# Upper block triangle of a similarity with column sums on VectorE, and two jobs moved to ScalarE

### Which function is being tuned?

```python
x = x + layernorm(attn(layernorm(x)))
x = x + layernorm(ffn(layernorm(x)))

def attn(data, W1, b1, W2):
    normed = data * rsqrt(maximum(sum(data * data, -1), 1e-12))
    sim = einsum('bnd,bmd->bnm', normed, normed)
    counter = sum(relu(sim), -1, keepdims=True)
    counter = softplus(counter @ W1 + b1)
    return concatenate([data, counter], -1) @ W2

def ffn(x, ...):                       # 128 -> 512 -> 512 -> 512 -> 128
    h = silu(x @ w1 * s1) * (x @ w2 * s2)
    h = gelu(h @ h1 * s_h1)
    h = gelu(h @ h2 * s_h2)
    return h @ w3 * s_w3
```

### Which lines change?

Of the similarity only the blocks on and above the diagonal are computed: row block i covers columns from 128*i on. ScalarE's row sums then cover that part, and Relu's output of row blocks 0 to 6 is added up on VectorE in `acc` (block 0 is written there directly, `column_sums` adds six more per batch). `counter` adds the column sums by further fp32 matmuls with a matrix of ones. `weights_rest` moves from a VectorE reduction to a ScalarE copy with a running sum. `norm2` of groups 2 and 3 moves from GpSimd to ScalarE, with a small shift that GpSimd prepares. The orders of all engines' programs are new; among others all four softplus evaluations stand ahead of the first silu, so that one load of ScalarE's function table is gone. Two matmuls are added to the warm-up.

```diff
 NR = BG * GT
+    COL_ADDS = NR - 2
...
+        acc = sb("acc", [P, B, BW])
...
-            def norm2(g):
+            def shift(g):
+                s = step(nc.gpsimd.tensor_scalar(neg_mean[:, 2, g], mv[:, 2, g, :, 0], -1.0, 0.0,
+                                                 ALU.mult, ALU.add))
                 pool.wait_ge(rstd_ready[2], g + 1)
-                normalise(2, g, x1[:, g], nrm[:, g], rstd[:, 1, g], range(GT), norm2_pool)
+                pool.wait_ge(pool_step, s)
+                nc.gpsimd.tensor_tensor(shift2[:, g], neg_mean[:, 2, g], rstd[:, 1, g],
+                                        ALU.mult).then_inc(shift2_ready, 1)
...
+                    if i >= 3:
+                        act.wait_ge(col_added, COL_ADDS * b + i - 2)
+                    elif i and b:
+                        act.wait_ge(col_added, COL_ADDS * b)
                     pair = ps_up[:, 2 * (n % 2):2 * (n % 2) + 2].rearrange("p a n -> p (a n)")
-                    nc.scalar.activation(relu_sink[:, n % 2], pair, ACT.Relu,
+                    dst = relu_sink[:, n % 2] if i else acc[:, b]
+                    nc.scalar.activation(dst[:, i * P:], pair[:, i * P:], ACT.Relu,
                                          accum_out=rows[:, b, i:i + 1]).then_inc(relu_done, 1)
...
+            def weights_rest(i):
+                c, w = parts[i]
+                loaded = [s for c0, c1, s in blocks if c0 <= c < c1][0]
+                act.wait_ge(loaded, 16)
+                nc.scalar.activation(w_lo[:, c:c + w], wf[:].bitcast(U16)[:, 2 * c:2 * (c + w):2], ACT.Copy,
+                                     accum_out=lo_most[:, i:i + 1]).then_inc(rest_done, 1)
+            def norm2(g):
+                act.wait_ge(shift2_ready, g - BG + 1)
+                for t in range(GT):
+                    ins = nc.scalar.activation(nrm[:, g, t], x1[:, g, t], ACT.Identity, bias=shift2[:, g, t:t + 1],
+                                               scale=rstd[:, 1, g, t:t + 1])
+                ins.then_inc(norm2_act, 1)
...
             relu_sums(0, [4])
             relu_sums(0, [5])
+            n_high(2)
             z_size(0)
-            n_high(2)
-            n_high(3)
             nc.scalar.preload_act_table_set("natural_log_exp_and_others")
             softplus_exp(0)
             relu_sums(0, [6])
+            n_high(3)
             z_positive(0)
+            softplus_ln(0)
...
+            relu_sums(1, [6])
+            weights_scaled(1)
+            relu_sums(1, [7])
             z_size(2)
-            relu_sums(1, [6])
             softplus_exp(2)
-            relu_sums(1, [7])
+            softplus_ln(2)
+            z_positive(2)
             a_high(0)
-            softplus_ln(2)
+            z_size(3)
+            softplus_exp(3)
+            softplus_ln(3)
             nc.scalar.preload_act_table_set("silu_and_others")
             silu(0, [0])
-            z_positive(2)
             silu(0, [1])
+            z_positive(3)
+            up_hi(0, 0)
+            silu(0, [2])
+            weights_high(2)
             a_high(1)
-            silu(0, [2])
-            up_hi(0, 0)
+            silu(0, [3])
+            weights_scaled(2)
+            silu(1, [0])
             up_hi(0, 1)
-            silu(0, [3])
-            z_size(3)
-            silu(1, [0])
             up_hi(0, 2)
+            up_hi(0, 3)
             silu(1, [1])
-            up_hi(0, 3)
-            z_positive(3)
...
-            nc.scalar.preload_act_table_set("natural_log_exp_and_others")
-            softplus_exp(3)
-            softplus_ln(3)
             nc.scalar.preload_act_table_set("gelu_and_others")
...
             gelu(1, 0, [1])
+            norm2(2)
             gelu(1, 0, [2])
             gelu(1, 0, [3])
             a_high(2)
+            norm2(3)
...
-                if n >= 2 and h == 0:
+                if n >= 2 and (h == 0 or i >= GT):
                     pe.wait_ge(relu_done, n - 1)
                 pe.wait_ge(n_lo_ready, BG * b + max(h, i // GT) + 1)
+                first = max(i * P, h * GW)
                 r = slice(b * BW + i * P, b * BW + (i + 1) * P)
-                c = slice(b * BW + h * GW, b * BW + (h + 1) * GW)
-                dst = ps_up[:, 2 * (n % 2) + h]
+                c = slice(b * BW + first, b * BW + (h + 1) * GW)
+                dst = ps_up[:, 2 * (n % 2) + h, first - h * GW:]
                 nc.tensor.matmul(dst, n_hi[:, r], n_hi[:, c], start=True, stop=False)
                 nc.tensor.matmul(dst, n_hi[:, r], n_lo[:, c], start=False, stop=False)
                 mm = nc.tensor.matmul(dst, n_lo[:, r], n_hi[:, c], start=False, stop=True)
@@ -665,7 +702,8 @@
             def similarity(b, rs):
                 for i in rs:
-                    sim_half(b, i, 0)
+                    if i < GT:
+                        sim_half(b, i, 0)
                     sim_half(b, i, 1)
...
+                pe.wait_ge(ones_set, 1)
                 pe.wait_ge(relu_done, (g + 1) * GT)
+                pe.wait_ge(col_added, COL_ADDS * b + (COL_ADDS if i else GT - 1))
                 for t in range(GT):
                     j = i * GT + t
-                    mm = nc.tensor.matmul(ps_row[:, i, t * P:(t + 1) * P],
-                                          rows[:, b, j:j + 1].to_broadcast([P, P]), ident[:], start=True, stop=True)
+                    o = ps_row[:, i, t * P:(t + 1) * P]
+                    mm = nc.tensor.matmul(o, rows[:, b, j:j + 1].to_broadcast([P, P]), ident[:], start=True,
+                                          stop=(j == 0))
+                    if j:
+                        mm = nc.tensor.matmul(o, ones[:], acc[:, b, j * P:(j + 1) * P], start=False, stop=True)
                 mm.then_inc(count_ready, 1)
...
+            def column_sums(b, i):
+                n = b * NR + i
+                dve.wait_ge(relu_done, n + 1)
+                if i > 1:
+                    dve.wait_ge(col_added, COL_ADDS * b + i - 1)
+                c = slice((i + 1) * P, BW)
+                nc.vector.tensor_tensor(acc[:, b, c], acc[:, b, c], relu_sink[:, n % 2, c],
+                                        ALU.add).then_inc(col_added, 1)
...
-            def weights_rest(i):
-                c, w = parts[i]
-                loaded = [s for c0, c1, s in blocks if c0 <= c < c1][0]
-                dve.wait_ge(loaded, 16)
-                s = step(nc.vector.tensor_reduce(lo_most[:, i:i + 1], wf[:].bitcast(U16)[:, 2 * c:2 * (c + w):2],
-                                                 AX.X, ALU.max))
-                if i == len(parts) - 1:
-                    dve.wait_ge(vec_step, s)
-                    nc.vector.tensor_reduce(lo_any[:], lo_most[:], AX.X, ALU.max).then_inc(lo_any_ready, 1)
             def flag_out():
                 dve.wait_ge(lo_all_ready, 1)
-                nc.vector.tensor_copy(flag[:], ps_row[0:1, 1, 0:1]).then_inc(flag_ready, 1)
+                nc.vector.tensor_reduce(flag[:], ps_row[0:1, 1, 0:len(parts)], AX.X, ALU.add).then_inc(flag_ready, 1)
...
-            weights_rest(3)
-            weights_rest(0)
+            columns()
+            column_sums(0, 4)
+            column_sums(0, 5)
+            weights_low(0)
             attn_weights_low()
-            weights_rest(1)
-            weights_rest(2)
-            weights_rest(4)
             n_low(2)
             n_low(3)
-            weights_rest(5)
-            weights_low(0)
+            softplus_sum(0)
             scale_data(0)
-            flag_out()
-            softplus_sum(0)
+            column_sums(0, 6)
             softplus_low(0)
             scale_data(1)
             attn_out(0)
+            attn_moments(0)
+            flag_out()
```

More of the change, by code:

```diff
@@ L86, in build @@
         lo_most = sb("lo_most", [P, 6])
-        lo_any = sb("lo_any", [P, 1])
         flag = sb("flag", [1, 1])
@@ L106, in build @@
         neg_mean = sb("neg_mean", [P, 4, G, GT])
+        shift2 = sb("shift2", [P, G, GT])
         n_hi = sb("n_hi", [P, G * GW], F16)
@@ L154, in build @@
         norm2_vec = sem("norm2_vec")
-        norm2_pool = sem("norm2_pool")
+        norm2_act = sem("norm2_act")
+        shift2_ready = sem("shift2_ready")
         norm3_ready = sem("norm3_ready")
@@ L164, in build @@
         relu_done = sem("relu_done")
+        col_added = sem("col_added")
         count_ready = sem("count_ready")
@@ L186, in build @@
         w_lo_ready = sem("w_lo_ready")
-        lo_any_ready = sem("lo_any_ready")
+        rest_done = sem("rest_done")
         lo_all_ready = sem("lo_all_ready")
@@ L368, in _ @@
             pool.wait_ge(pool_step, step(nc.gpsimd.memset(neg_half[:], -0.5)))
+            n_rows(2)
             row_length(0)
-            n_rows(2)
+            row_length(1)
             n_rows(3)
-            row_length(1)
+            softplus_hi(0)
             weights_high(0)
-            softplus_hi(0)
             weights_high(1)
-            weights_high(2)
-            row_length(2)
-            softplus_hi(1)
             rstd_pow(1, 0)
```

(156 more changed lines are left out.)

23 lines of the change are left out of this document (12 added, 11 removed).

### What did one profiled run look like?

The page is one execution under the profiler, slowest core; times in us unless marked ns, Lnnn a source line. Parts: engine busy times, 40 slices in busy tenths (PEclk is TensorE's granted clock), DMA queues, the critical chain, the costliest instruction groups (busy, mean ns, idle before and its releaser), DMA issues.

```text
span 139.3 us, 2320 instructions
## 1 busy us (share of the span) xinstructions
PE 119.8 (86%) x722; PEld 60.7 (44%) x722; DVE 110.7 (79%) x348; ACT 107.5 (77%) x173; POOL 47.0 (34%) x72
## 2 busy tenths in 40 slices
PE   6958999889956989899999994999989999999600
PEld 2333376545524523544444433645533444464500
DVE  0989999587998889899999995698518877459790
ACT  3137999999997999997777698599999777773700
POOL 2000591197273002400338995000000034997100
PEclk9999999999999999999999999999999999999985
DMA  5999200000000000000000000000000000021202
GB/s 165 277 308 386 74 0 0 5 0 2 0 0 5 0 0 0 0 2 5 0 0 2 0 0 0 0 5 0 0 5 5 0 0 0 0 80 75 75 5 80
DMA packets 3758, 5.43 MB, mean 39 GB/s; under 512 B 416, under 2 KB 1824, under 8 KB 3744
## 3 DMA queue, kind: packets, MB, share of 16 engines
q1 hardware_dynamic: 3744, 5.25, 11.2%
HBM read 4.20 MB, written 1.05 MB: 38 GB/s over the span
## 4 chain that ended last, share of the span: by engine, by line
PE 34%; DVE 32%; ACT 17%; issue 7%; POOL 5%; DMA 2%; DVEq 0%
PE ps_two L727 9%; PE ps_two L730 9%; DVE stats L937 6%; ACT silu_f L482 4%; ACT relu_sink L425 4%; DVE he_lo L1038 4%; DVE x L1019 3%; PE ps_up L659 3%; DVE w_lo L1112 3%; PE ps_up L661 2%; PE ps_up L660 2%; POOL nrm L326 2%; DVE ho_lo L1061 2%; DVE mv L940 2%; DMA x<-data 2%
## 5 line engine op out<-in xcount | busy, mean ns | idle before, releaser
L317 POOL TENSOR_TENSOR rstd<-base,neg_half 128x4 f32<-128x4 f32 x11 | 14.1, 1281 | 48.7 <-DVE base L946 48.6
L727 PE MATMUL ps_two<-ho_hi,w_hi 128*128 128x512 f16 x64 | 24.2, 379 | 1.3 <-ACT gelu_f L506 1.2
L727 PE MATMUL ps_two<-he_hi,w_hi 128*128 128x512 f16 x64 | 24.3, 379 | 0.1
L730 PE MATMUL ps_two<-he_lo,w_his 128*128 128x512 f16 x64 | 24.3, 379 | 0.0
L730 PE MATMUL ps_two<-ho_lo,w_his 128*128 128x512 f16 x64 | 24.2, 379 | 0.0
L506 ACT ACTIVATE gelu_f<-ps_two,colk 128x512 f32<-128x512 f32 x32 | 21.9, 684 | 0.6 <-DVE sink L1038 0.6
L425 ACT ACTIVATE relu_sink<-ps_up 128x1024 f32<-128x1024 f32 x16 | 16.4, 1025 | 1.1 <-PE ps_up L661 1.0
L502 ACT ACTIVATE ho_hi<-ps_two,colk 128x512 f16<-128x512 f32 x16 | 11.0, 687 | 7.3 <-PE ps_two L730 7.3
L1038 DVE CUSTOM_DVE_ANT_0 ho_lo<-gelu_f,ho_hi 128x512 f16<-128x512 f32 x16 | 11.3, 719 | 5.2 <-ACT gelu_f L506 5.2
L502 ACT ACTIVATE he_hi<-ps_two,colk 128x512 f16<-128x512 f32 x16 | 11.0, 688 | 4.2 <-PE ps_two L730 4.1
L1061 DVE SCALAR_TENSOR_TENSOR ho_lo<-ho_hi,gate_f 128x512 f16<-128x512 f16 x16 | 10.9, 711 | 4.1 <-ACT ho_hi L491 4.1
(11 more groups left out here) (124 smaller groups left out, 261.5 us busy)
## 6 DMA issues: line engine op xcount, KB each, us to landing
wf<-h_w SPq DMA_DIRECT2D x2, 1024.0 KB, 9.6
x<-data SPq DMA_DIRECT2D x4, 256.0 KB, 3.4
wf<-up_w SPq DMA_DIRECT2D x1, 512.0 KB, 6.2
out<-x SPq DMA_DIRECT2D x2, 256.0 KB, 2.0
out<-x SPq DMA_DIRECT2D x4, 128.0 KB, 2.3
wf<-w_w SPq DMA_DIRECT2D x1, 256.0 KB, 10.8
aw<-attn_w SPq DMA_DIRECT2D x1, 128.0 KB, 4.0
ident<-identity SPq DMA_DIRECT2D x1, 64.0 KB, 2.9
```

Of the source, the lines that this page charges most:

```text
L317: nc.gpsimd.tensor_tensor(rstd[:, n - 1, g], base[:, n - 1, g], neg_half[:, 0:GT], ALU.pow).then_inc(rstd_ready[n], 1)
L727: nc.tensor.matmul(dst, w_hi[:, w], hi, start=first, stop=False)
L730: return nc.tensor.matmul(dst, w_for_lo, lo, start=False, stop=last)
```

### How long did it take before?

| what | value |
|---|---|
| median of 3 runs | 141.15 us (140.93 to 142.82) |
| the profiled execution's own time | 141.06 us |
| its span | 139.3 us |
| TensorE matmul busy | 119.8 us (86%), 722 instructions |
| VectorE busy | 110.7 us (79%), 348 instructions |
| ScalarE busy | 107.5 us (77%), 173 instructions |
| GpSimd busy | 47.0 us (34%), 72 instructions |
| mean granted TensorE clock | 0.983 |

### Did it help?

New time over old: 1.0103, so slower.

The changed kernel takes 143.36 us (median of 23 runs, 142.15 to 145.9) against 141.48 us before (23 runs, 140.88 to 142.82). The ratio is 1.0103, with a 95% interval of 1.0076 to 1.0130: about 1% slower. It compares the means of the executions in the chip's undisturbed state (the one of 145.9 us is left out), so it is not the quotient of the two medians. The profiled execution has a span of 141.5 us against 139.3 us, and its mean granted clock is 0.956 against 0.983. TensorE was busy 118.2 us (119.8 before), VectorE 112.3 (110.7), ScalarE 110.0 (107.5), GpSimd 44.4 (47.0).

What follows compares the result with a forecast made beforehand. No single engine was taken to bound the front, VectorE being busy throughout 60 to 65 us. Gains of about 1.5, up to 1 and about 2 us, against about 1 us, made 3.5 off 141.15: 137.6 us, 8 in 10 between 133.5 and 142.

Steps and rivals of the forecast that it cites:

- TensorE's 6 us are mostly hidden: Front: similarity loses at most 9.2 us, counters return some 3 us; mostly hidden because VectorE and ScalarE keep their load.
- The prices of the moved work: Front: column additions 7.6 us, Relus down up to 7.2 us, weight passes about 5.6 us plus reading their sums.
- VectorE's extra work: Front, in a stretch VectorE bounds: reductions leave (6.6 us), column additions come (7.6 us), about 1 us against the gain.
- 1.5 us from a front in which Relu and similarity wait less for each other: Front: about 1.5 us expected to reach the end of the kernel from shorter waits between Relu and similarity.
- Up to 1 us from the table load: ScalarE: one table load of 1.28 us goes, of which up to 1 us reaches the end.
- About 2 us from the second normalisation: Groups 2 and 3: 3.13 us on GpSimd, on the chain, should take about 1.1 us on ScalarE.
- The way in which it could come out slower: Column additions and ScalarE's passes delay softplus and first feed-forward product some 4 us: 144.5 us; slower by over 2%, 0.14.

### Why was the prediction wrong?

The forecast was 137.6 us, 3.5 us faster; the kernel takes 143.36 us against 141.48 us before, about 1% slower. The main cause of the measured outcome is TensorE's clock. The change opens three waits on TensorE, 2.0 us at 21 us and then 2.13 and 1.75 us around 48 us, and behind these waits its clock is granted at half: 512-column products step by 0.43 us instead of 0.22, and the granted clock is 0.82, 0.84 and 0.66 in stretches where it was 1.00 before. With 24 products of a zero tile put into these three waits the clock stayed at 1.00 from 20 to 55 us and the kernel took 141.28 us, level with the one before (ratio 0.9988, interval 0.9959 to 1.0017). Without filling, with group 3's softplus put back, one execution kept its clock at 1.00 behind the first wait, and its first feed-forward product came at 43.10 us, as with filling (43.11), while in the changed kernel it came at 43.81. The clock is thus the whole loss against the kernel before.

The Trainium skill ("TensorE: Matmul & The Clock Gate", section "What's actually happening") says that TensorE's clock is gated between 1.2 and 2.4 GHz by how busy the engine has lately been. The traces agree, with 0.43 against 0.22 us a step behind the waits, and no such step once the waits were filled.

The clock is not the whole miss. Of the 5.8 us between forecast and measurement it accounts for 2.1 us; the other 3.7 us are gains that were expected and were not there with the clock at 1.00 either (141.28 us, not 137.6). Point by point:

- **"TensorE's 6 us are mostly hidden" was right.** The change takes 9 us of similarity products off TensorE and adds 3 us of counters' products. With all similarity products computed again the kernel took 145.74 us (ratio 1.0321 against the change's 1.0103): 9 us of products were worth about 3 us. But the prediction took the hidden time to be free of cost. This is the step that failed: it summed instructions at the prices of the kernel before, in which TensorE kept its full clock from 10 to 90 us, and did not ask where TensorE would newly wait and what that does to the price of the products behind it. The first wait stands where the saved products were, and went when they were put back; the two later ones, for VectorE's gate and rows, stayed (2.1 and 1.7 us), so the saved products did not open them.
- **The prices of the moved work were right.** Column additions 7.5 us (7.6 forecast), counters' new products 0.22 us each, Relus down by 6.1 us (up to 7.2 forecast), the passes over the weights 5.9 us plus 1.2 us of reads on ScalarE (5.6 plus reads). For VectorE's extra work the forecast charged 1 us: with the clock held and the additions cut to 8 columns, one execution reached the hidden layer 1.05 us earlier, but ten of them spread from 140.09 to 142.52 us, so the time does not confirm it.
- **"1.5 us from a front in which Relu and similarity wait less for each other" came to 0.3 us.** The first feed-forward product moved from 44.07 to 43.81 us. GpSimd's rows of the first norm slowed beside the column additions, from 1.75 and 1.91 us per group to 2.50 and 3.60; with the additions cut to 8 columns they took 1.73 us for each group. The stretch at half clock behind the wait for them took another 0.7 us: with the clock held the first product came at 43.11 us.
- **"Up to 1 us from the table load" is not separated by any run.** The price was read from a load at 21.54 us, which stays (21.04 us); the one that went had stood at 54.03 us, ahead of group 3's softplus.
- **"About 2 us from the second normalisation" did not come.** The forecast put 1.1 us on ScalarE in place of 3.13 us on GpSimd. No row stood behind the 1.1 us: the rows of group 2 or 3 took 1.66 us, and GpSimd must first prepare a shift. For group 3, whose rows had been on the chain, the way from the start of the power on GpSimd to the transposes on TensorE took 5.0 us (80.81 to 85.78), as before (80.64 to 85.69). For group 2 it fell from 6.0 us (73.61 to 79.58) to 4.0 (77.16 to 81.14). TensorE's wait of 1.8 us for GpSimd's rows is gone, but two waits for gates, 1.2 us together, are new behind it. TensorE came out of this stretch as far behind as it went in: 3.3 us at the 121st of its 512-column feed-forward products (79.17 us against 75.87) and 3.3 us at the 169th (94.71 against 91.42).
- **The rest of the expected gain was lost in the two later waits, for the first gates and for group 1's rows.** With the clock held TensorE was 0.96 us ahead of the kernel before at its first feed-forward product and 2.9 us behind at its 25th (54.49 us against 51.58). Group 1's transposes came at 50.60 us instead of 45.80, and at 49.91 us with the clock held. Part of the reason is in the trace: the group's softplus product starts at 40.02 us instead of 33.94, and its second rows took 2.29 us on VectorE beside GpSimd's weight passes; with these passes moved away they took 1.11 us. That a better order would win the time back is not shown: moving group 1's counter up gave 146.81 us, putting group 3's softplus back behind the silus gave 148.83 us, and moving the passes put the same cost on group 0 and gave 143.56 us.
- **The way in which it could come out slower was named wrongly.** The forecast feared that column additions and ScalarE's passes would delay the first feed-forward product by 4 us. It came 0.26 us earlier; the loss lies behind it, between 44 and 57 us.

The Trainium skill ("SBUF — State Buffer", section "SBUF: two separate sides") says that VectorE and GpSimd share one pair of ports, held for a whole instruction by whichever started first, a VectorE operation with two inputs in SBUF (or in a two-port mode) or a GpSimd operation. The slowed rows on GpSimd (2.50 and 3.60 us against 1.73) agree with it: the median of their eight instructions was 0.448 us and the longest took 1.932 us, while with the additions cut none took over 0.448 us. What keeps VectorE's rows at 2.29 us beside GpSimd's passes the runs show only as a fact.

### What carries over to other kernels?

Work taken off TensorE is worth something only as far as the engines that feed it get faster too: here 9 us of products were worth 3.1 us. A wait on TensorE, whether such a saving or a new order opens it, can cost more than itself, since the products behind it may run at half clock. So for every new wait that a change opens on TensorE, read the granted clock of the stretch behind it, and as a test put harmless products into the wait: if the time comes back, it was the clock and not the wait. When work moves between VectorE and GpSimd, look at what runs on the other of the two in the same microseconds.

### What did the runs show of the hardware that was not expected?

- The clock did not fall behind every such wait. In the changed kernel the wait of 2.0 us for GpSimd's rows at 20.7 us was followed by 0.82 and 0.84; in two kernels whose TensorE programs are the same up to there (group 3's softplus put back, and group 1's counter moved up) the wait was 2.0 us as well and the clock stayed at 1.00 from 20 to 30 us. The kernel before waited 1.8 us for GpSimd's second rows at 84 us, and its TensorE was busy for only 2.55 of the 5 us from 40 to 45 us, at a clock of 1.00 both times. What decides it the runs do not show.
- Four 128x128 tiles scaled and shifted by per-partition columns took 1.66 us on ScalarE from SBUF, and 1.11 us on VectorE with GpSimd quiet; a Relu of 128 columns from PSUM took 0.27 us on ScalarE. The forecast of 1.1 us for ScalarE, four times that Relu, was a third too low.
- GpSimd's weight passes doubled VectorE's rows in both orders that were measured: 2.29 us for group 1 in one, 2.62 us for group 0 in the other, against 1.11 us without them.
